# Unread TensorE products in three idle times of an attention, router and expert kernel

## What was changed

A helper `keep_busy(n, bank)` issues n float32 products of the identity with 512 columns of the shared weights into the bank `ps_m`, which nobody reads in between. It is called with 6 once ScalarE has finished the squares of the second half (first attention only), with 12 (first attention) and 9 (second) behind the tiny product of `badp`, and with 10 at the start of the first router. In the second attention TensorE also waits for the scores of the first half, which ScalarE reads from the same bank.

```diff
             pe.wait_ge(s_ev, T)
 
+            def keep_busy(n, bank):
+
+
+                for _ in range(n):
+                    mm(bank[:], ident[:], w_sh[:, 0, 0:512], start=True, stop=True)
+
             def attention(h):
                 o = h * HALF
-
+                if h == 0:
+                    pe.wait_ge(rowsq_rd, 2 * HALF)
+                    keep_busy(6, ps_m)
+                else:
+                    pe.wait_ge(sc_rd, 1)
                 pe.wait_ge(bad_rd, h + 1)
                 mm(ps_s[0][0:1, 0:1], badp[:], ones_e[:, 0:1], start=True, stop=True).then_inc(bad_mm, 1)
+                keep_busy((12, 9)[h], ps_m)
                 for j in range(HALF):
                     b0 = o + j // TB * TB
                     pe.wait_ge(a_rd, b0 + TB)
@@ -864,6 +875,9 @@
             def router(h):
                 o = h * HALF
                 pe.wait_ge(x1_rd, o + HALF)
+                if h == 0:
+                    keep_busy(10, ps_m)
+
                 def logits(j):
 
                     pe.wait_ge(zt_ev, o + j + 1)
```

## What the kernel has to compute

```python
# attention part; h = ctx_512 (4, 512, 128), adj_raw = layernorm(x)
sim = jnp.einsum('bhnd,bhmd->bnm', Q, K) / (jnp.sqrt(jnp.float32(d)) * H)
k = max(1, int(n * TOP_K_RATIO))                       # 153 of 512
threshold = jax.lax.top_k(sim, k)[0][:, :, -1:]
A = jax.nn.sigmoid(sim) * (sim >= threshold)
A = (A + jnp.swapaxes(A, -1, -2)) * 0.5
x = x + (1.0 - gamma) * adj_raw + gamma * A

# feed-forward part; z = layernorm(x)
scores = jax.nn.sigmoid(z @ gate_w)
_, selected = jax.lax.top_k(scores + expert_bias, 2)
shared = (silu(z @ shared_gate_w) * (z @ shared_up_w)) @ shared_down_w
for e in range(16):
    g, u = jnp.split(z @ experts_gate_up[e], 2, axis=-1)
    routed = routed + comb[:, e:e + 1] * (silu(g) * u @ experts_down[e])
x = x + shared + routed
```

## Where the time went without the edit

| | |
|---|---|
| time before, median of 3 runs | 457.73 us (454.94 to 458.1) |
| the profiled execution | 455.84 us, span 454.0 us |
| busy share of the span | PE 79%, DVE 61%, ACT 52%, POOL 42% |
| granted TensorE clock, mean | 0.908 of full speed |
| 62.0 to 74.4 us: PE busy, granted clock | 0.19 us, 0.50 |
| 74.4 to 80.3 us (first attention) | 5.83 us, 0.51 |
| 80.3 to 88.0 us (first attention) | 7.54 us, 1.00 |
| 88.0 to 93.2 us | 0.00 us, 0.73 |
| 93.2 to 97.0 us (first router) | 3.71 us, 0.50 |
| 97.0 to 111.0 us (first router) | 10.87 us, 0.99 |
| 111.0 to 140.0 us (shared expert) | 29.00 us, 1.00 |
| 140.0 to 145.2 us | 0.19 us, 0.98 |
| 145.2 to 148.7 us (second attention) | 3.49 us, 0.54 |
| 148.7 to 157.4 us (second attention) | 8.70 us, 1.00 |

### Its profile

How to read it: one execution, slowest core, us unless ns; L and a number is a source line. 1 busy time by engine, 2 the same in 40 slices (tenths; PEclk the granted TensorE clock), 3 DMA queues, 4 the chain that set the end, 5 groups by cost and what they waited for, 6 DMA issues and landing times.

```text
span 454.0 us, 7854 instructions
## 1 busy us (share of the span) xinstructions
PE 356.7 (79%) x1598; PEld 256.0 (56%) x1599; DVE 276.6 (61%) x696; ACT 236.6 (52%) x486; POOL 190.0 (42%) x169
## 2 busy tenths in 40 slices
PE   3970004777995999997999999999999999998700
PEld 2320002454442546775668888878888888886500
DVE  0898996599997560697863233255494967745100
ACT  2779847626625555672363333355685965726200
POOL 4050000063152066575784234568565447243240
PEclk9995555979998999997999999999999999998965
DMA  7930000040000075063439668788989779743651
GB/s 224 380 152 0 0 1 0 0 177 12 0 1 1 1 266 221 1 197 140 146 112 334 207 165 226 157 193 173 251 176 251 230 256 294 239 53 50 86 69 24
DMA packets 25055, 62.06 MB, mean 137 GB/s; under 512 B 5120, under 2 KB 6400, under 8 KB 22976
## 3 DMA queue, kind: packets, MB, share of 16 engines
q1 hardware_dynamic: 16288, 40.94, 25.7%
q0 software_dynamic: 8736, 20.77, 24.0%
HBM read 42.70 MB, written 19.01 MB: 136 GB/s over the span
## 4 chain that ended last, share of the span: by engine, by line
PE 50%; DMA 16%; DVE 15%; issue 6%; ACT 5%; POOL 2%; POOLq 1%; ACTq 1%; SPq 1%; DVEq 0%
PE ps_gu L916 6%; DMA out<-y,row_i 6%; PE ps_gu L898 5%; DMA out<-y_late,row_i 5%; PE ps_gu L900 5%; PE ps_gu L899 5%; PE ps_y L934 5%; PE ps_s L862 4%; DMA out<-y,last_rows 3%; PE ps_s L846 3%; DVE ctx_sb L1139 3%; PE ps_s L949 2%; PE ps_m L875 2%; PE ps_s L860 2%; PE ps_y L898 2%
## 5 line engine op out<-in xcount | busy, mean ns | idle before, releaser
L1314 DVE TENSOR_TENSOR w_low<-w_raw,w_high (+1 forms) x48 | 60.4, 1290 | 15.6 <-ACT w_high L693 15.2
L898 PE MATMUL ps_gu<-w_high,xh 128*128 x156 | 64.4, 413 | 0.4 <-issue 0.3
L900 PE MATMUL ps_gu<-w_high,xl 128*128 x156 | 61.4, 394 | 0.0
L899 PE MATMUL ps_gu<-w_low,xh 128*128 x156 | 61.1, 392 | 0.0
L474 POOL DMA_INDIRECT xg<-z_dram,tok_i x39 | 46.6, 1196 | 25.5 <-DVE hb L1416 13.3
L693 ACT ACTIVATE w_high<-w_raw (+1 forms) x48 | 48.6, 1052 | 11.3 <-issue 7.0
L1408 DVE TENSOR_TENSOR xl<-ps_s,xh 128x512 fp32r<-128x512 f32 x39 | 26.8, 688 | 30.7 <-ACT xh L716 30.6
L1416 DVE SCALAR_TENSOR_TENSOR hb<-ps_gu,xg,sg 128x256 f32<-128x256 f32 x39 | 18.8, 483 | 40.1 <-ACT sg L758 34.5
L446 POOL TENSOR_SCALAR z_sb<-x_sb,rstd,nb 128x512 f32<-128x512 f32 x16 | 14.1, 895 | 63.3 <-DVE nb L1267 58.5
L493 POOL DMA_INDIRECT out<-y_late,row_i x14 | 24.0, 1717 | 38.3 <-DMA out<-y,row_i 16.4
L758 ACT ACTIVATE sg<-ps_gu 128x256 f32<-128x256 f32 x39 | 14.8, 380 | 44.9 <-PE ps_gu L900 44.9
(11 more groups left out here) (235 smaller groups left out, 789.7 us busy)
## 6 DMA issues: line engine op xcount, KB each, us to landing
w_raw<-in_L_ffn_experts_gate_up SPq DMA_DIRECT2D x16, 1024.0 KB, 5.2
w_raw<-in_L_ffn_experts_down SPq DMA_DIRECT2D x16, 512.0 KB, 5.9
x_sb<-in_x SPq DMA_DIRECT2D x4, 1024.0 KB, 9.2
z_dram<-z_sb SPq DMA_DIRECT2D x16, 256.0 KB, 2.5
out<-x_sb SPq DMA_DIRECT2D x1, 2048.0 KB, 7.6
out<-x_sb SPq DMA_DIRECT2D x2, 1024.0 KB, 5.0
xg<-z_dram,tok_i POOLq DMA_INDIRECT x39, 5.4
w_sh<-in_L_ffn_shared_gate_w SPq DMA_DIRECT2D x1, 512.0 KB, 13.0
```

The lines of the kernel that those rows point to most:

```text
L898: mm(bank, high[:, ks], w_of(w[0], k), start=(k == 0), stop=False)
L899: mm(bank, high[:, ks], w_of(w[1], k), start=False, stop=False)
L900: last = mm(bank, low[:, ks], w_of(w[0], k), start=False, stop=(k == n - 1))
L1314: v.tensor_tensor(low[:, cs], raw(e)[:, cs], high[:, cs].bitcast(f32), ALU.subtract).then_inc(wl_rd, 1)
```

## Measured

The kernel now needs 1.4% more time.

| | before | changed |
|---|---|---|
| median of 15 runs | 456.45 us | 459.94 us |
| ratio, 95% interval | | 1.0137 (1.0098 to 1.0176) |
| the profiled execution | 455.84 us, span 454.0 us | 454.72 us, span 452.9 us |
| granted TensorE clock, mean | 0.908 | 0.945 |

The change made the kernel slower: by 3.5 us in the medians of all 15 runs (0.8%), by 6.2 us (4.5 to 8.0) in the ratio, which sets fast runs alone side by side and so leaves out more of the long runs of before than of the changed kernel. The profiled execution of the changed kernel was the shortest of its 15, so its span is not to be set beside that of before. Its stages can be.

The account below looks back on a forecast made before the run. TensorE, VectorE and ScalarE were taken to pass the work on, TensorE always busy from 111 us to the second attention. Terms +2.3, +1.2 and +0.9 sum to +4.4 us, a little less for later waits: 461.6 us, range 457.0 to 465.0.

Parts of the forecast that it names:

- a little less, where later waits swallow part: Whole kernel: the three stage terms sum to +4.4 us, a little less because later waits take up part of the delay.
- First attention, forecast +2.3 us: First attention: twelve products end near 79.7 us, real work is ready at 74.47; queue takes 5.2, clock returns about 3.
- the six cost little ahead of VectorE's flag: First attention: six products end at about 69.2 us instead of leaving TensorE free at 67.4; VectorE wants the flag at 69.6.
- four tiles ran slow before: First attention: four of eight tiles ran slow before; at full clock all take 1.30 us each, giving back about 3 us.
- Second attention, forecast +0.9: Second attention: nine products take 7.7 us, to 147.9; eight full-clock tiles end at 158.3 against 157.36 us.
- Router, forecast +1.2: Router: ten products take 8.6 us against 5.4 idle; start moves about 3.9, net +1.2 us.
- the better clock returns: Router: the clock returns some of the 3.9 us; sixth tile's copy ends about 1.2 us behind ScalarE's turn to signs.
- The way by which the time could have ended on the other side: All three stages: products queue faster than 0.86 us or clock rises earlier, saving about 3, 1, 2; some 452 us; chance 0.12.

## Review

### Why the prediction was right on the outcome and wrong on one term

The forecast was 461.6 us (457.0 to 465.0), 3.9 over the 457.73 us known then, from terms of +2.3, +1.2 and +0.9 us, together +4.4 and "a little less, where later waits swallow part". The medians of 15 runs gave 459.94 us against 456.45, 3.5 us up, and the ratio 1.0137 (1.0098 to 1.0176). By that ratio the kernel is slower by over 1%, to which the forecast gave 0.42; the medians alone are 0.8% apart, within the 1% to which it gave 0.46.

The main cause of the loss is that the products issued ahead of both attentions last longer than the idle time they fill. Each is a float32 product of 512 columns and takes 0.86 us at full clock, the twelve 10.57 us together, where the first four masked tiles of the first attention were ready about 5 us after they began. VectorE then waited 4.49 us for TensorE. With the twelve cut to seven, the nine of the second attention to five and the six to four, the stretch from the end of ScalarE's squares to the end of the second attention became 6.9 us shorter than in the changed kernel, and the median went from 3.5 us over that of before to 0.6 under it (454.42 against 455.05 us, taken together); with eighteen instead of twelve the first attention grew by 5.4 us and the median rose to 467.63 us, 12.6 over before.

Point by point:

- First attention, forecast +2.3 us by a late start of 5.2 us of which the clock gives back 3: measured +2.58. The queue was forecast to end near 79.7, and real work began at 79.39 in an execution that started 0.5 us earlier. That the six cost little ahead of VectorE's flag (its reading of the tiny product, which releases ScalarE's masks) held: the idle time of ScalarE ahead of the masks was 9.21 us against 9.18, though in a kernel with the first attention's products alone it was 9.67. One reading was wrong: not four tiles ran slow before but two and part of a third (2.62, 2.56 and 1.54 us against 1.30 at full clock). They come to 2.8 us all the same, so the term stood.
- Second attention, forecast +0.9: measured +1.13, and the same 1.13 when the nine products were the only ones in the kernel. Part of the agreement is luck. In three kernels without products there the stage took 16.98, 17.20 and 18.53 us, with them 18.33, so by the profile that one compares with the nine cost between 1.35 us and nothing.
- Router, forecast +1.2: this term was mis-sized. It measured +0.36, with the other products and with the ten alone. The late start was right, 4.1 us against a forecast of 3.9. The step that failed is what "the better clock returns": the sixth tile's copy was put 1.2 us behind the point where ScalarE turns to its signs (its share of the threshold search for the second half), which leaves about 7.9 us from the first transposes to the sixth tile's, 0.6 less than the 8.47 of before. It was 6.96, 1.5 less: at full clock the transposes of the first two tiles took 1.04 us and not 1.94, the first logits 1.05 and not 1.89. The rest was nearly all taken up by the 2.18 us for which ScalarE had waited for VectorE's search.
- The price of the ten is still not settled by this. In a kernel with the first attention's products only, the same stage took 21.56 us and not 23.76, so the ten can cost up to 2.2 us. The comparison with before hides this, as there the stage was 23.40: fourteen short operations of VectorE's search took 5.87 us with GpSimd busy throughout, against 3.63 in the kernel of 21.56.
- "A little less, where later waits swallow part": nothing was swallowed up to the experts. The stretch from the second attention's end to VectorE's table of experts took 51.95 and 51.96 us.
- The sum of the stages from the end of ScalarE's squares to the end of the second attention, +4.08 us, lies between the medians' +3.5 and the lower end of the ratio's interval, +4.5. What remains between stages and totals is in the routed experts, whose length scatters by several microseconds between executions (292.1 to 301.2 us from the second attention's end to the end of the profiled executions), and was not resolved.

The way by which the time could have ended on the other side, products that queue faster than 0.86 us each, did not come: twelve took 10.57 us and eighteen 15.72, so each one more took 0.858. What the Trainium skill says in "FP8 and Floating Point Precision" under "TensorE Precision Notes", that true float32 takes four passes through the array, leads to an estimate of 4 x 512 columns at 2.4 GHz, 0.853 us; the trace agrees with its 0.858.

The clock's part of the idea was sound. At full clock an attention tile takes 1.30 us and at half clock 2.56, and with queues that end in time the first attention took 23.77 us instead of 25.96 and the second 16.23 instead of 17.20. The profile of before had 2.8 and 1.6 us to give back there; about 0.55 of each was lost because VectorE adds the first tile only when it has made all eight masked ones. In the first attention of a kernel whose queues ended in time its additions began at 77.61 us, and the third tile's products waited for them until 78.51, at whatever clock.

### What to carry to other kernels

Products that only keep TensorE's clock up must end before the real work is ready: count them by the duration of one at each clock level, take the idle time from the trace, and round down. Every one too many cost its full 0.86 us on the path here, while the gain is fixed. Look for the wait that comes next: when the clock was up, VectorE's order of work bounded the tiles. And judge each queue both with and without the others, because a stage that waits for another engine hides the cost of a queue until that engine comes earlier. Compare with more than one profile of the kernel before: its second attention took from 16.98 to 18.53 us in three profiles with the same program there.

### What the runs showed of the hardware

How long TensorE stays at half clock after it begins to work differs from one execution to the next in the same place. In the second attention, with the same program and the same idle time of 5.0 us ahead, it was 2.8, 3.2 and 6.0 us in three profiles, and the stage took 16.98, 17.20 and 18.53 us; six unread products took 7.41, 7.61 and 7.86 us.

The Trainium skill says in "TensorE: Matmul & The Clock Gate", in the part on the clock gate, that the number of slow products varies from run to run with the phase of the gate at the kernel's start. The traces agree that it varies; by what, they do not show.

After a wait of TensorE of 3.26 us the next 16 records, two tiles' logits, ran at a granted clock of 0.50 for 3.0 of the 3.39 us that they took; after a wait of 2.15 us in the same place they ran at 1.00 and took 1.92. Each was seen in one profile.

VectorE's short operations on 128x8 elements took 0.16 to 0.20 us where GpSimd was idle, and many of them 0.47 to 0.72 us where it was at work. The fourteen of one step of the threshold search took 5.87 us with GpSimd busy throughout and 2.83 us with GpSimd busy for 1.27 us. That GpSimd's work is the cause is read from this and was not tested by itself.
